# Permuting the feed-forward input through DRAM, and quantising its first token tile, inside the weight stage of a decoder layer

## The edit

The statistics of X (`bn_stats`) move into the tail of cross attention, between the additions to X. The weight stage normalises X, takes its maximum (over partitions by a transpose and a small product, instead of on GpSimd), transposes each tile to features by tokens, and stores pairs of tiles to DRAM, half of the tokens in each of two tensors. Indirect DMAs on GpSimd's queue read the rows back in the order of `ri_in`, 4 for each half; TensorE transposes the tiles back, and ScalarE copies them to a tensor `XP`. The first tile is quantised there, all on VectorE. The transposed weight units have 4 PSUM banks instead of 8, and are shared out anew between ScalarE and VectorE. The prologue of the feed-forward with its one-hot matrix and its products is gone.

```diff
+                if t:
+                    own.wait()
+                    own.mark(layernorm_tile(nc, X, stats, t - 1))
                 dve.wait_ge(s["bc_free"], t + 3)
                 own.mark(nc.vector.tensor_tensor(X[:, t, :], X[:, t, :], scaled[:, t % 2, :], ALU.add))
+            own.wait()
+            own.mark(layernorm_tile(nc, X, stats, NT - 1))
...
+        NB, NX, HT = 4, 2, NT // 2
...
+        FIRST, LATE = 4, len(BACK) - 4
+        def on_dve(b):
+            return FIRST <= b < LATE and (b - FIRST) % 5 in (0, 2, 3)
...
+            for j in range(HT):
+                h, c = divmod(j, HT // 2)
+                sp.wait_ge(xt_ready, 2 * j + 2)
+                sp.dma_start(scratch_x[h].rearrange("(k p) n -> p k n", p=P)[:, :, c * 2 * P:(c + 1) * 2 * P], xT[:, j])\
+                    .then_inc(x_stored[h], 16)
+        @block.gpsimd
+        def _(pool):
+            for h in range(2):
+                pool.wait_ge(x_stored[h], 16 * HT // 2)
+                for k in range(KT):
+                    pool.indirect_dma_start(
+                        out=xg[:, h, k, :], out_offset=None, in_=scratch_x[h][:, :],
+                        in_offset=bass.IndirectOffsetOnAxis(ap=idx_in[:, k:k + 1], axis=0)).then_inc(x_gathered[h], 16)
...
+            def feature_rows(t):
+                pe.wait_ge(xn_ready, t + 1)
+                if t >= NX:
+                    pe.wait_ge(xt_ready, t - NX + 1)
+                for k in range(KT):
+                    ins = nc.tensor.transpose(TB[t % NX][:, k, :], xn[:, t % NX, k * P:(k + 1) * P], ident)
+                ins.then_inc(xt_full, 1)
+            def token_rows(t):
+                h, c = divmod(t, HT)
+                pe.wait_ge(x_gathered[h], 16 * KT)
+                if t >= NX:
+                    pe.wait_ge(xp_read, t - NX + 1)
+                for k in range(KT):
+                    ins = nc.tensor.transpose(GB[t % NX][:, k, :], xg[:, h, k, c * P:(c + 1) * P], ident)
+                ins.then_inc(xp_full, 1)
...
+            for b in range(FIRST):
+                back(b)
+            for t in range(NT):
+                feature_rows(t)
+                back(FIRST + 2 * t)
+                back(FIRST + 2 * t + 1)
+            for b in range(FIRST + 2 * NT, LATE - 2):
+                back(b)
+            pe.wait_ge(xt_ready, NT)
+            pe.wait_ge(gmax_ready, 1)
+            nc.tensor.transpose(TB[0][0:1, 0, :], g1[:, :], ident).then_inc(top_row, 1)
+            back(LATE - 2)
+            back(LATE - 1)
+            pe.wait_ge(ones_ready, 1)
+            pe.wait_ge(top_ready, 1)
+            nc.tensor.matmul(TB[1][:, 0, 0:1], ones[:, :], top[:, :], start=True, stop=True).then_inc(top_spread, 1)
+            for t in range(HT):
+                token_rows(t)
+                back(LATE + t)
+            for t in range(HT, NT):
+                token_rows(t)
+            pe.wait_ge(xp_read, NT - 1)
+            pe.wait_ge(aq_ready, 1)
+            for k in range(KT):
+                ins = nc.tensor.transpose(GB[0][:, k, :], xq[:, k * P:(k + 1) * P], ident)
+            ins.then_inc(at_full, 1)
...
+            copy(ident16[:, :], ident).then_inc(id_ready, 1)
+            act.wait_ge(var_ready, 1)
+            nc.scalar.activation(rs[:, :], rs[:, :], ACT.Sqrt).then_inc(root_ready, 1)
+            for b in range(FIRST):
+                back(b)
+            for t in range(NT):
+                act.wait_ge(xt_full, t + 1)
+                copy(xT[:, t // 2, :, (t % 2) * P:(t % 2 + 1) * P], TB[t % NX][:, :, :]).then_inc(xt_ready, 1)
+                back(FIRST + 2 * t)
+                back(FIRST + 2 * t + 1)
+            for b in range(FIRST + 2 * NT, LATE):
+                back(b)
+            for t in range(NT):
+                act.wait_ge(xp_full, t + 1)
+                copy(XP[:, t, :], GB[t % NX][:, :, :].rearrange("p k n -> p (k n)")).then_inc(xp_read, 1)
+                if t < HT:
+                    back(LATE + t)
+            act.wait_ge(at_full, 1)
+            copy(A16[:, 0, :, 0:P], GB[0][:, :, :]).then_inc(a_hi, 1)
...
+            for t in range(NT):
+                if t >= NX:
+                    dve.wait_ge(xt_full, t - NX + 1)
+                nc.vector.tensor_scalar(xn[:, t % NX, :], X[:, t, :], mv[:, t, 0:1], rs[:, t:t + 1],
+                                        ALU.subtract, ALU.mult).then_inc(xn_ready, 1)
+                if t >= 1:
+                    back(FIRST + 2 * t - 2)
+                    back(FIRST + 2 * t - 1)
+                dve.wait_ge(xn_ready, t + 1)
+                own.mark(nc.vector.tensor_reduce(gmax[:, t:t + 1], xn[:, t % NX, :], AX.X, ALU.max,
+                                                 apply_absolute_value=True))
+            own.wait()
...
+            nc.vector.tensor_reduce(g1[:, :], gmax[:, :], AX.X, ALU.max).then_inc(gmax_ready, 1)
+            for b in range(FIRST + 2 * NT - 2, LATE - 2):
+                back(b)
+            dve.wait_ge(top_row, 1)
+            nc.vector.tensor_reduce(top[:, :], TB[0][0:1, 0, :], AX.X, ALU.max).then_inc(top_ready, 1)
+            back(LATE - 2)
+            back(LATE - 1)
+            dve.wait_ge(top_spread, 1)
+            own.link(nc.vector.tensor_copy(gall[:, :], TB[1][:, 0, 0:1]))
...
+            dve.wait_ge(xp_read, 1)
...
+            own.link(nc.vector.tensor_tensor(blocks(xq[:, :]), xb, spread(rec[:, :], P, DM // QB16), ALU.mult))
+            round_fp8(nc, own, xq[:, :], mm[:, :])
...
+            nc.vector.tensor_tensor(xq[:, DM - SPLIT:], xq[:, DM - SPLIT:], res[:, :], ALU.add).then_inc(aq_ready, 1)
+            dve.wait_ge(a_hi, 1)
+            own.link(nc.vector.tensor_tensor(A16[:, 1, :, 0:P], GB[0][:, :, :], A16[:, 0, :, 0:P], ALU.subtract))
...
-            nc.gpsimd.partition_all_reduce(gall[:, :], g1[:, :], P, RMAX).then_inc(s["gall_ready"], 1)
...
-            for t in range(NT):
-                if t >= 2:
-                    dve.wait_ge(s["xt_full"], t - 1)
-                nc.vector.tensor_scalar(xn[:, t % 2, :], X[:, t, :], mv[:, t, 0:1], rs[:, t:t + 1],
-                                        ALU.subtract, ALU.mult).then_inc(s["xn_ready"], 1)
-                dve.wait_ge(s["xn_ready"], t + 1)
-                own.mark(nc.vector.tensor_reduce(gmax[:, t:t + 1], xn[:, t % 2, :], AX.X, ALU.max,
-                                                 apply_absolute_value=True))
...
-                    for k in range(KT):
-                        ins = nc.vector.tensor_scalar(hot[:, k, :], rif[:, :], iota[:, k:k + 1], None, ALU.is_equal)
-                    ins.then_inc(s["hot_ready"], 1)
...
-            token_ratios(0)
-            token_rounding()
-            token_products(0)
-            a_lo(0)
...
-            def gather(t):
-
-                pe.wait_ge(s["xt_ready"], t + 1)
-                if t >= 2:
-                    pe.wait_ge(s["xp_read"], t - 1)
-                for k in range(KT):
-                    ins = nc.tensor.matmul(GA[t % 2][:, :], xT[t][:, k, :], hot[:, k, :],
-                                           start=(k == 0), stop=(k == KT - 1))
-                ins.then_inc(s["xp_full"], 1)
...
```

More of the change, by code:

```diff
@@ L34 @@
 I32 = mybir.dt.int32
-C_ID, C_COS, C_SIN, C_MASK, C_ONES, C_PICK, C_IOTA, C_END = 0, 128, 192, 256, 320, 352, 480, 484
+C_ID, C_COS, C_SIN, C_MASK, C_ONES, C_PICK, C_END = 0, 128, 192, 256, 320, 352, 480
 C_COMMON = C_ONES
@@ L57, in shape_constants @@
     c[:, C_PICK:C_PICK + P] = (p[:, None] % 32 == p[None, :] // 64)
-    c[:, C_IOTA:C_IOTA + KT] = p[:, None] + P * np.arange(KT)[None, :]
     return c
@@ L901, in _, with cross_phase @@
                 out_tile(1, t)
-def cross_phase(nc, X, const, const_in, gather_rows, ctx_loaded, ctx_in, ctxT_in, WqT, WkT, Wv, WoT, bo, gain, sem):
+def cross_phase(nc, X, stats, const, const_in, gather_rows, ctx_loaded, ctx_in, ctxT_in, WqT, WkT, Wv, WoT, bo, gain, sem):
     with ExitStack() as stack:
@@ L1416, with weight_phase @@
 RMAX = bass.bass_isa.ReduceOp.max
-def weight_phase(nc, X, st, mv, rs, const, w16, wd16, halves, g_mid, scratch_d, sem):
+def weight_phase(nc, X, st, XP, gall, floor, A16, const, w16, wd16, halves, idx_in, g_mid, scratch_d, scratch_x, sem):
     with ExitStack() as stack:
@@ L1427, in ps @@
             return stack.enter_context(nc.psum_tensor(name, shape, dt))
-        NB = 8
+        NB, NX, HT = 4, 2, NT // 2
         ident = const[:, C_ID:C_ID + P]
         ident16 = sb("p_ident16", [P, P], F16)
+        g1 = sb("p_g1", [P, 1])
+        amax = sb("p_amax", [P, DM // QB16])
+        scale = sb("p_scale", [P, DM // QB16])
+        rec = sb("p_rec", [P, DM // QB16])
+        xq = sb("p_xq", [P, DM])
+        mm = sb("p_mm", [P, DM])
+        res = sb("p_res", [P, SPLIT])
+        o_amax = sb("p_o_amax", [P, 3, SPLIT // QB16])
@@ L1432, in weight_phase @@
+        mv = sb("p_mv", [P, NT, 2])
+        rs = sb("p_rs", [P, NT])
+        gmax = sb("p_gmax", [P, NT])
+        down16 = sb("p_down16", [P, 2, KT, FF], F16)
+        xn = sb("p_xn", [P, NX, DM])
```

(149 more changed lines are left out.)

2 lines of the change are left out of this document (removed).

## The program it belongs to

```python
x = x + attention(layernorm(x))
x = x + cross_attention(layernorm(x), ctx)
# feed-forward on x2 = layernorm(x)
g  = max(max(abs(x2)) / (448 * 6), 1e-8)          # one number for all 1024 tokens
xr = (x2 / g)[:, ri_in]                           # features permuted
normal = fp8_block_qdq(xr[:, :384])               # blocks of 16, fp8 e4m3 grid
q1 = fp8_block_qdq(xr[:, 384:]); q2 = fp8_block_qdq(xr[:, 384:] - q1)
A  = concat([normal, q1, q2])                     # the kernel adds q1 + q2
gate, up = A @ Wg.T * g, A @ Wu.T * g             # Wg, Wu: int4 grid, columns by ri_in
h = silu(gate) * up                               # then quantised again, permuted by ri_mid, times Wd
```

## Where the time went without the edit

| | |
|---|---|
| time, median of 3 runs | 1662.5 us (1660.22 to 1667.63) |
| profiled execution | 1656.22 us, span 1654.2 us |
| TensorE matmul busy | 1463.8 us, 88% of the span |
| VectorE busy | 1330.5 us, 80% |
| ScalarE busy | 808.0 us, 49% |
| GpSimd busy | 302.5 us, 18% |
| mean DMA traffic | 47 GB/s |

### Its profile

One profiled execution on the slowest core, in us unless ns is written; L12 is line 12 of the kernel. 1 busy time (PEld: TensorE's weight loads), 2 busy tenths in 40 slices (PEclk: granted clock), 3 DMA queues, 4 the chain that ended last, 5 costly groups with the idle time before them and its releaser, 6 DMA issues. The chain is left out here.

```text
span 1654.2 us, 33328 instructions
## 1 busy us (share of the span) xinstructions
PE 1463.8 (88%) x13796; PEld 900.8 (54%) x13796; DVE 1330.5 (80%) x1900; ACT 808.0 (49%) x1314; POOL 302.5 (18%) x270
## 2 busy tenths in 40 slices
PE   5778999999999999999999997678888879997576
PEld 3556566666566566566665653244444454665233
DVE  5688987987897897888888983499999683776995
ACT  3565555655655646556546432286676642221221
POOL 2010220220220220221121021063443101221000
PEclk9999999999999999999999999799999979999698
DMA  5111311220220220211211100301111020000000
GB/s 180 43 34 43 98 53 32 92 68 16 92 68 15 92 68 23 89 57 31 91 41 58 35 23 18 87 7 35 48 46 43 4 76 1 0 0 0 7 20 26
DMA packets 79886, 77.03 MB, mean 47 GB/s; under 512 B 15696, under 2 KB 61520, under 8 KB 79760
## 3 DMA queue, kind: packets, MB, share of 16 engines
q1 hardware_dynamic: 70944, 52.46, 10.4%
q0 software_dynamic: 8672, 22.56, 4.4%
q10 hardware_dynamic: 144, 0.16, 0.0%
HBM read 64.61 MB, written 10.55 MB: 45 GB/s over the span
## 5 line engine op out<-in xcount | busy, mean ns | idle before, releaser
L725 PE MATMUL OB<-o,aT 128*128 128x512 f16 x1536 | 339.1, 381 | 10.9 <-DVE o L508 10.9
L725 PEld LDWEIGHTS OB<-o,aT 128*128 128x128 f16 x1536 | 150.2, 98 | 195.6 <-issue 11.8
L725 PE MATMUL PJ<-w,XT 128*128 128x128 f16 x3072 | 184.1, 220 | 6.2 <-ACT lk_swap L379 6.2
L725 PEld LDWEIGHTS PJ<-w,XT 128*128 128x128 f16 x3072 | 178.8, 99 | 15.5 <-ACT lk_swap L379 8.7
L725 PE MATMUL PJ<-XT,w 128*128 128x512 f16 x768 | 173.9, 383 | 0.7 <-ACT lv L379 0.7
L379 ACT ACTIVATE lv<-PJ 128x512 f16<-128x512 f32 x64 | 38.2, 597 | 197.6 <-PE PJ L725 197.6
L725 PEld LDWEIGHTS PJ<-XT,w 128*128 128x128 f16 x768 | 74.2, 99 | 86.9 <-issue 4.6
L368 POOL DMA_DIRECT2D scratch<-unit x22 | 12.7, 582 | 573.6 <-DVE unit L618 573.6
L1905 PE MATMUL f_YB<-wd_ffn,f_hT 128*128 128x512 f16 (+1 forms) x264 | 69.4, 430 | 23.2 <-DVE f_hT L1795 23.2
L1108 POOL TENSOR_TENSOR x_qs<-x_qs,x_qsum 128x1024 f32<-128x1024 f32 x32 | 60.9, 1903 | 138.7 <-DVE x_qsum L1181 138.7
L660 DVE TENSOR_REDUCE k_raw<-s_sb 128x16 f32<-128x1024 f32 x32 | 39.0, 1220 | 51.6 <-ACT s_sb L470 51.6
(11 more groups left out here) (235 smaller groups left out, 3066.2 us busy)
## 6 DMA issues: line engine op xcount, KB each, us to landing
w_raw<-w_q SPq DMA_DIRECT2D x32, 256.0 KB, 2.7
w_raw<-w_lv SPq DMA_DIRECT2D x32, 256.0 KB, 3.4
o_raw<-w_o SPq DMA_DIRECT2D x8, 1024.0 KB, 5.7
o_raw<-w_lo SPq DMA_DIRECT2D x8, 1024.0 KB, 9.0
scratch<-unit POOLq DMA_DIRECT2D x20, 256.0 KB
p_down<-scratch_d SPq DMA_DIRECT2D x4, 688.0 KB, 7.3
X<-x SPq DMA_DIRECT2D x8, 256.0 KB, 4.6
kv_raw<-w_k SPq DMA_DIRECT2D x8, 256.0 KB, 4.2
```

The lines of the kernel that those rows point to most:

```text
L725: last = nc.tensor.matmul(out, lhs(a), rhs(b), start=(n == 0), stop=(n == 3 * len(pairs) - 1))
```

## Expected

Around the change the stages stand one behind the other, so each length counts in full. Tail 5, new stage 38 and slow start 2.5, less the old 61.5, gave -16 us: 1646 us, range 1638 to 1656.

## On the chip

Run time went down by 1.2%.

The changed kernel takes 1641.4 us (median, 1640.0 to 1647.9) where the kernel before takes 1661.4 us in the same series: a ratio of 0.988, with a 95% interval of 0.985 to 0.991, or 20 us less.

What follows compares the result with a forecast made beforehand.

Steps and rivals of the forecast that it cites:

- float32 one-hot products: In the prologue: products filling TensorE for 30.4 us go, leaving only the first tile's quantisation, hidden behind them so far.
- The forecast that the trip is hidden: In the new weight stage: store about 4 us, reads about 6; the first tile's quantisation runs beside this, ending near 34.
- The statistics in cross attention's tail: In cross attention's tail, where VectorE is the chain: statistics add 8 x 0.68 = 5.1 us, taken as +5.
- The new stage up to the gate products: Weight stage as a chain, with first quantisation, transposes, two parts and the block's end: 38 us, replacing 61.5 us.
- The last stored transpose: In the weight stage: after inverse root, tile copies and weight copies, the last tile stands at about 19 us.
- Its store: In the weight stage, after the last tile: storing its half to DRAM costs about 4 us.
- the four reads: In the weight stage, after the store: four indirect reads cost about 6 us, one landing in 3.4 us.
- The end of the trip: In the weight stage: last tile, store, reads, and transposing back and copying four tiles (about 4 us) reach 33 us.
- The first tile's quantisation: On VectorE beside the trip: some 8.5 us from about 25.5 us, ending near 34.
- The slow start of the gate products: At the gate products, after TensorE idles and its granted clock drops: an estimated 2.5 us.
- The way it could have ended slower: Weight stage: lockstep through few banks (+11 us), serial reads behind a slow store (+10 us or more); about 1667 us; slower 0.06.

## Looking back

### Why the prediction was right

The forecast was 16 us less; 20 us less were measured. The main cause is the one it named: 28 us of float32 one-hot products left TensorE, which had no room to hide them, and the trip through DRAM that replaces them is hidden beside weight transposes and the first tile's quantisation, so the stretch from the weight stage's start to the first gate product fell from 61.8 to 36.6 us.

**It needs both halves.** The overlap alone, with the products kept but moved into the weight stage, took 1662.3 us, as much as the kernel before with 1661.8 us (ratio 0.9998, 0.9978 to 1.0018): TensorE was then busy 51.9 of 57.9 us. The products alone, replaced in the old prologue by plain transposes that do not permute, won 12.5 us (ratio 0.9925, 0.9898 to 0.9953), not 28, because the first tile's quantisation, hidden behind the products so far, surfaced: it stood alone from 1374.3 us to the gate products at 1389.9 us. Together they win 20 us. What the new way to the maximum over partitions and the smaller number of banks add to this was not tried.

**The forecast that the trip is hidden** held. Without the store and the reads the changed kernel took 1641.4 us, the same median, and the stretch was 0.5 us shorter (36.0 us): with or without the trip the first tile's quantisation ended 32.3 us after the stage's start, and the trip held its transposes up by only 0.7 us more. With that tile quantised behind the stage instead, the kernel took 1654.3 us: VectorE then idled 12.3 us while the trip ended, and the tile cost 12.7 us behind it. Without this place for the first tile the change would thus have won 7.5 us instead of 20.

**The terms of the sum.** By the stretches 20.4 us were won; the 4 us beyond the forecast lie in three terms.
- The statistics in cross attention's tail were put at 5 us (eight times 0.68 us); the tail grew by 3.5 us. One round of product and addition took 1.38 us before and takes 1.85 us with a statistic between them, 0.47 us more and not 0.68: the addition, which needs the product, began 0.77 us after it (1322.42 and 1323.19 us), whereas the statistic begins 0.66 us after the product and the addition 0.60 us after the statistic (1328.26, 1328.92 and 1329.52 us). Put back into the weight stage, the statistics lengthened that by 6.0 us, so moving them won 2.1 us in the one pair of traces.
- The new stage up to the gate products was put at 38 us, and took 36.6. Its parts were off both ways. The last stored transpose was expected 19 us after the start and stood at 16.5 us; here the forecast had added up wrongly, since its own terms (about 2 us to the inverse root, eight tile copies of 0.60 us, nine or ten weight copies of 1.02 us) make 16 to 17 us. Its store took 5.4 us instead of 4, the four reads 7.9 us instead of 6. The end of the trip, put at 33 us, thus came at 33.8 us: these errors cancelled, which is luck. The first tile's quantisation ended at 32.3 us instead of 34, and what came behind it took about as long as forecast.
- The slow start of the gate products was put at 2.5 us. The start was slow, as forecast (the first 24 gate products took 5.2 us instead of 3.5), but all that follows the first gate product grew by only 1.3 us.

**The way it could have ended slower**, a weight stage in lockstep through four banks and reads that go one behind another, did not occur. In the stage TensorE waited 0.9 us for normalised tiles and the trace shows no wait for a bank of the weights, the stores landed in 3.5 to 5.2 us, and the four reads of a half were issued 1.25 us apart and each landed in 3.4 to 4.7 us, so they overlapped.

Not tried: the trip through DRAM with nothing beside it. The second half's store and reads, 5.4 and 7.9 us, suggest that it would cost more in a prologue of its own than the plain transposes did, but no run shows it.

### What to carry to other kernels

A permutation by a one-hot product in float32 was paid here on TensorE, the engine that was least free; a trip through DRAM with indirect reads was paid in latency, of which about 0.5 us was left to see because other work stood beside it. Before moving work under another stage, see whether that stage's busiest engine has room: moving the products without replacing them won nothing. And what the removed work hid comes to light with its own length: here the first tile's quantisation, 12.7 us when it stood alone, had to be given a new cover for the change to earn its full 20 us.

### What the runs showed of the hardware

**Float32 products.** In the kernel before, TensorE made four products of 512 columns for each tile, each product two records of the trace, and at a granted clock of 1.00 (1378 to 1390 us) ScalarE's copies of these tiles came 3.43 us apart: 0.86 us a product. The float16 gate products, also at 1.00, began 1.75 us apart for 12 of 344 columns, which scales to 0.217 us for 512 columns. A float32 product thus took 4.0 times a float16 product. The Trainium skill says in "FP8 and Floating Point Precision", section "TensorE Precision Notes", that true float32 takes four passes through the array; the trace agrees (4.0). Float32 transposes were not so dear: at a granted clock of 1.00 four of 128 by 128 took 0.60 to 0.66 us in the changed kernel, 0.15 to 0.165 us each, and sixteen float16 ones 1.06 us, 0.066 us each, a factor of 2.3 to 2.5.

**The granted clock after a thin stretch.** With the products kept in the weight stage, TensorE was busy until 1401.5 us and paused 2.5 us before the feed-forward; the granted clock stayed at 1.00, and the first 12 gate products took 1.92 us:

```profile
1403.98 1.92 PE L1968 MATMUL f_GA<-w_ffn,f_A 128*128 128x344 f16 x12 [2.53 <-DVEq L1801]
```

In the changed kernel it had little to do from 1375 to 1385 us, and its clock was at 1.2 instead of 2.4 GHz for a part of the time until 1391 us, as the granted clock (the third column from the right) shows in the table by stretch:

```profile
1375.00:1380.00 5.00, 1.51 (x10) 1.15 (x11) 4.59 (x13) 3.21 (x5) 0.13 (x1) 0.91 0.29 98
1380.00:1385.00 5.00, 2.64 (x12) 2.00 (x11) 1.48 (x4) 2.30 (x5) 0.00 (x0) 0.75 0.00 0
1385.00:1391.00 6.00, 5.89 (x29) 3.44 (x30) 2.84 (x7) 1.44 (x2) 2.67 (x3) 0.72 0.00 0
1391.00:1400.00 9.00, 9.00 (x65) 6.22 (x63) 5.75 (x17) 1.13 (x3) 0.92 (x1) 1.00 0.01 3
```

The first 12 products took 2.86 us. All that follows the first gate product took 253.0 us in the first case, 254.5 us in the second, and 255.5 us where the first tile was quantised behind the stage and TensorE idled 11.2 us. The Trainium skill's "TensorE: Matmul & The Clock Gate" (Part 1, "What's actually happening") says that "the default state is throttled, and activity releases the throttle"; the trace agrees, with 0.72 where the products begin and 1.00 from 1391 us on.

**GpSimd after a maximum over partitions.** With plain transposes in the old prologue, GpSimd began its first addition for the first tile at 1380.04 us, 2.7 us after VectorE had released it at 1377.34 us, with no wait that the trace shows; with the tile quantised behind the changed stage, it began 0.07 us after the release (1389.93 to 1390.00 us). In the first case it had done the maximum over partitions 6.9 us earlier (until 1373.19 us), in the second it had done none before. The maximum alone does not explain it: the kernel before has it too, and there the addition began 0.09 us after its release, but 7.8 us after the maximum's end (1370.91 to 1378.72 us). The traces would fit a delay of about 6.9 us that runs from the maximum's end and was hidden in the kernel before; this was not tested. The 2.7 us lie on the path to the gate products of the kernel with plain transposes.
